# Three edits to a DLRM tower with complex attention: who makes the map low parts, who issues eight stores, and in which order the last stage's head loads

## The chip, the cores and the metric

One NeuronCore of a Trainium2 chip. TensorE (PE) multiplies; VectorE (DVE), ScalarE (ACT) and GpSimd (POOL) work elementwise; SyncE (SP) only issues transfers here. The engines run their own programs and meet at semaphores; sixteen DMA engines serve the queues of SP and of ACT. The metric is the device time of one execution in microseconds, of which the profiled span is all but about 2 us.

## What is computed

```python
e = stack([tbl_n[ids[:, n]] for n in range(4)])            # strengths, 4 x 4 per row, 1024 rows
sr, si = (gelu(ln(x @ W1.T + b1)) @ W2.T + b2  for the real and the imaginary encoder)   # 4 tokens of 512
q, k, v = complex projections of sr, si; mag = sqrt(ar ** 2 + ai ** 2 + 1e-8) / 8
out = softmax(mag) @ v;  attn_r, attn_i = out_r @ Wo_r.T + bo_r, out_i @ Wo_i.T + bo_i
R = einsum('bnd,ned->bne', attn_r, int_Wr) - einsum('bnd,ned->bne', attn_i, int_Wi)
I = einsum('bnd,ned->bne', attn_r, int_Wi) + einsum('bnd,ned->bne', attn_i, int_Wr)
f = cos(phase between the tokens i and j) * strength[..., None]
sup = sum over j of f * (R, I);  sup /= norm(sup)
amp = sqrt(|sup @ meas|^2);  z = gelu(ln(amp @ post_W.T + post_b))
h = relu(concat([z, r_x]) @ W_top1 + b);  h = relu(h @ W_top2 + b);  y = h @ W_top3
```

All is float32. Where precision matters a product is made of three passes over split operands: a = a_hi + a_lo, a_hi the operand rounded to float32r by ACT, a_lo the rest by a subtraction, and a b = a_hi b_hi + a_hi b_lo + a_lo b_hi.

## The kernel before

Four stages follow each other, each a block of one program per engine: `encoders`, `attention`, `interact` and `finish`. At the end of a block each engine drains, and all meet before the next block begins. The edits touch the end of the second, the third, and the head of the fourth.

**attention** works through 8 chunks (CH) of 128 rows in two halves of the heads (hh). For each half ACT copies four results out of PSUM (`take_o`, o_out, L740) and VectorE makes their low parts (`take_o_low`, o_low, L829). SP writes both to the DRAM tensor o_dram: `store_o(c, hh)`, L606, 8 stores of 128 KB of the high part, then 8 of the low part. After the last chunk's projections SP first requests what the next stage starts with (Wo, L634; the first attention outputs, L636; the first maps, L639), then runs `store_o(7, 0)` and `store_o(7, 1)`: 32 stores, the last work of the block. The semaphore o_stored[hh] counts landings.

**interact** has 8 units (UNITS), two halves h of 512 rows for each of 4 tokens n. A unit is four steps j of two output tiles r (24 matmuls a step) that multiply by Wo. ACT takes each tile (`raw_a`, a_raw, L1228, then its high part, L1231), VectorE makes the low parts (`low_a`, L1310) and the sum of both (`sum_a`, L1315), ACT the sum's high part (`high_sum`, L1235). a_raw has two buffers, so PE waits for the a_raw of the step before. Then four tiles m of 36 matmuls multiply with the token's maps (`product`), three real products for one complex. VectorE and ACT turn each into z, unit vectors and flags, which SP stores. The token's maps are three: `maps[:, 0]`, `maps[:, 1] + maps[:, 0]` (`add_maps`, L1302), `maps[:, 1] - maps[:, 0]` (`subtract_maps`, L1298). They are split in units with h = 0: ACT makes high parts 0, 1, 2 before step 0 and behind the sums of steps 0 and 1 (`high_m`, L1223). POOL makes low parts 0 and 1 (L1210) and VectorE low part 2 behind step 2 (`low_m`, L1306). SP's loads of the next maps (L1162) wait for POOL's two.

The last layer's product with r_x is spread over both blocks: 8 X steps of 16 matmuls (`multiply_x_step`, L1069), each with 1.25 MiB of input in one of two buffers (`load_x_step`, L1059 and L1060). ACT requests steps 0 and 1 at the end of `interact`, and PE runs them as its last work there.

**finish**: SP's program requests X steps 2 to 7, the unit planes and flags of a chunk (`load_unit`, 3 MiB, L1076 and L1078), its z (`load_z`, 2 MiB, L1084) and the weights, in the order written in the code, with a wait before each X step q until step q - 2 is done. VectorE works on the chunks ahead of PE (`products`, `flags`, `sums`), PE turns and measures a chunk (`turn_sup`, `measure`, `norm`), then `turn_amp`, `post`, `turn_y`, `top1` to `top3` follow for earlier chunks. VectorE's order in round c is `amplitude(c - 1)`, `sums(c + 1)`, `products(c + 2)`, `statistics`, `flags(c + 2)`, `normalize`. ACT's `first_coefficients(c)` needs the cosines of chunk c, and ACT does them before `measured_squares` of the round.

Of the kernel before, what the change touches and what calls it, by code (L numbers as in the profile page):

```python
# [25 lines left out]
F32 = mybir.dt.float32  # L26
# [5 lines left out]
P = 128  # L32
# [460 lines left out]
def attention(nc, sems, head, qkv_w, qk_bias, v_bias, ids, tables, st, s_dram, wo_w, int_w, o_dram):  # L493
    with ExitStack() as ctx:  # L494
# [93 lines left out]

        @block.sync
        def _(sp):  # L590
# [9 lines left out]
            def store_o(c, hh):  # L600
                for x, src, ready in ((0, o_out, o_set), (1, o_low, o_low_set)):
                    sp.wait_ge(ready, 8 * c + 4 * hh + 4 + CREDIT)
                    for r in range(2):
                        for par in range(2):
                            for d in range(2):
                                sp.dma_start(o_dram[r, x, :, par * HD:(par + 1) * HD, 2 * hh + d, bass.ds(c, 1), :]  # L606
                                             .rearrange("n p c b -> p n (c b)"),
                                             src[r * HD:(r + 1) * HD, hh, 2 * d + par].rearrange("p (n b) -> p n b", b=P)
                                             ).then_inc(o_stored[hh], 16)
# [31 lines left out]
            store_o(CH - 1, 1)  # L641
# [39 lines left out]
        def _(act):  # L681
# [83 lines left out]
            body(CH - 1, True)  # L765

# [262 lines left out]
ZB = 3  # L1029
# [58 lines left out]
def interact(nc, sems, last_head, head, wo_bias, int_w, x_t, topx_w, o_dram, z_dram, u_dram, f_dram):  # L1088
# [4 lines left out]
    with ExitStack() as ctx:  # L1093
# [36 lines left out]
        m_lo_pool = sem("m_lo_pool")  # L1130
# [22 lines left out]
        def _(sp):  # L1153
# [32 lines left out]
            for k, n, h in units:  # L1186
# [4 lines left out]
                for m in range(BT):  # L1191
# [5 lines left out]
                    if m == 0 and h == 0 and n + 1 < N:  # L1197
                        sp.wait_ge(m_lo_pool, 2 * n + 2)
                        for r in range(2):
                            load_w(n + 1, r)  # L1200
# [3 lines left out]
        def _(pool):  # L1204
            pool.memset(ones[:, :], 1.0)
            pool.memset(least[:, :], LEAST * 1e-3).then_inc(made, 1)
            for n in range(N):
                for x in range(2):
                    pool.wait_ge(m_hi_done, 3 * n + x + 1)
                    pool.tensor_tensor(m_lo[:, x, :], maps[:, x, :], m_hi[:, x, :].bitcast(F32),  # L1210
                                       ALU.subtract).then_inc(m_lo_pool, 1)

        @block.scalar
        def _(act):
# [41 lines left out]

            act.wait_ge(small_in, 16)
# [32 lines left out]
            roots(TILES - 1)  # L1290

        @block.vector
        def _(dve):
            def subtract_maps(n):
                for r in range(2):
                    dve.wait_ge(w_in[r], 16 * (n + 1))
                wait(dve, m_lo_dve, n)
# [6 lines left out]
            def low_m(n):  # L1304
                dve.wait_ge(m_hi_done, 3 * n + 3)
                dve.tensor_tensor(m_lo[:, 2, :], maps[:, 2, :], m_hi[:, 2, :].bitcast(F32), ALU.subtract).then_inc(m_lo_dve, 1)  # L1306
# [32 lines left out]
            for k, n, h in units:  # L1339
# [3 lines left out]
                for j in range(DT):  # L1343
# [6 lines left out]
                    if h == 0 and j == 2:  # L1350
                        low_m(n)
# [15 lines left out]
        def _(pe):  # L1367
# [13 lines left out]
            for k, n, h in units:  # L1381
# [11 lines left out]
                for m in range(BT):  # L1393
                    wait(pe, z_set, 2 * (BT * k + m) - 2)
                    if m == 0:
                        pe.wait_ge(a_lo_done, 3 * DT * (k + 1) - 3)
                        for x in range(3):
                            if h == 0 and x < 2:
# [571 lines left out]
```

## Time and profile before

| | |
|---|---|
| median of 3 runs | 3076.24 us (3075.56 to 3079.67) |
| the profiled execution | 3075.17 us, its span 3073.3 |
| PE, share of the span | 95% |
| VectorE, ACT, POOL | 47%, 34%, 26% |
| attention to interact, PE's first matmul | 2240.09 us |
| interact to finish, PE's last matmul of interact ends | 2710.7 us |

Times in the rows are microseconds from the start of the span. A row of a timeline gives start, duration, engine, source line, operation, out<-in and, in brackets, how long the engine stood idle before it and whom it waited for. Matmul durations overlap: the pace is the distance of two starts.

### The profile page before, as it was taken

What the parts mean: (1) busy time and instruction counts of PE and PEld (TensorE: products, weight loads), DVE (VectorE), ACT (ScalarE), POOL (GpSimd) and SP (SyncE); (2) the same over time, 40 slices, a digit from 0 to 9 for tenths busy, and PEclk for the clock granted to TensorE, in tenths of its full rate; (3) what the DMA queues carried; (4) which work ended last, traced back from release to release, by engine and by line L of the source; (5) the groups of instructions that cost most, each with busy time, mean ns of one, the idle gap of its engine ahead of it and who ended that gap; (6) DMA issues with size and microseconds to landing.
All of it is one profiled execution on the core that took longest, in us unless ns stands there. A gap on an engine that the chain in (4) does not pass through costs nothing. (4 is left out here: it accounts for less than half of the span.)

```text
span 3073.3 us, 41624 instructions
## 1 busy us (share of the span) xinstructions
PE 2927.1 (95%) x14816; PEld 2376.7 (77%) x14816; DVE 1454.6 (47%) x1617; ACT 1030.0 (34%) x1315; POOL 801.7 (26%) x338
## 2 busy tenths in 40 slices
PE   8999999999999999999799999999889999979998
PEld 7888788787888878788588888888767877835666
DVE  2125644312114545521244444455557777787970
ACT  3122523323112342421323333344335445412433
POOL 4444444344444444444340000000111011000000
PEclk9999999999999999999899999999989999999999
DMA  4333344544322234445533233332443653576310
GB/s 152 97 95 96 93 128 148 179 138 143 101 96 96 89 103 142 138 137 150 192 84 93 79 91 93 109 106 87 159 158 141 236 185 135 211 296 250 148 48 1
DMA packets 236951, 401.16 MB, mean 131 GB/s; under 512 B 16833, under 2 KB 150977, under 8 KB 227138
## 3 DMA queue, kind: packets, MB, share of 16 engines
q1 hardware_dynamic: 234690, 394.17, 39.3%
q10 hardware_dynamic: 1152, 5.77, 0.6%
q8 instruction: 56, 0.92, 0.1%
q0 software_dynamic: 1024, 0.07, 0.1%
q14 instruction: 29, 0.24, 0.0%
HBM read 289.84 MB, written 110.10 MB: 130 GB/s over the span
## 5 line engine op out<-in xcount | busy, mean ns | idle before, releaser
L208 POOL TENSOR_TENSOR w_lo<-raw,w_hi 128x1024 fp32r<-128x1024 f32 x264 | 656.4, 2486 | 824.5 <-ACT w_hi L224 824.5
L418 PE MATMUL acc<-act_hi,w_hi 128*128 128x512 f32 x1600 | 627.4, 392 | 30.0 <-DVE act_lo L380 13.7
L420 PE MATMUL acc<-act_hi,w_lo 128*128 128x512 f32 x1600 | 624.1, 390 | 0.0
L419 PE MATMUL acc<-act_lo,w_hi 128*128 128x512 f32 x1600 | 624.0, 390 | 0.0
L224 ACT ACTIVATE w_hi<-raw 128x1024 fp32r<-128x1024 f32 x264 | 279.5, 1059 | 911.7 <-PE acc L420 899.6
L418 PEld LDWEIGHTS acc<-act_hi,w_hi 128*128 128x128 f32 x1600 | 301.4, 188 | 98.8 <-issue 16.6
L419 PEld LDWEIGHTS acc<-act_lo,w_hi 128*128 128x128 f32 x1600 | 301.5, 188 | 63.2 <-issue 1.0
L420 PEld LDWEIGHTS acc<-act_hi,w_lo 128*128 128x128 f32 x1600 | 301.4, 188 | 62.8
L910 PE MATMUL proj<-s_hi,wt_hi 128*128 128x512 f32 x512 | 205.5, 401 | 19.5 <-DMA s_lo<-s_scratch 15.5
L328 DVE TENSOR_SCALAR stage<-acc,bias 128x512 fp32r<-128x512 f32 x64 | 47.8, 746 | 366.3 <-PE acc L420 365.8
L661 POOL TENSOR_TENSOR pt<-w_t,mask 128x2048 f32<-128x2048 f32 x16 | 60.4, 3773 | 577.2 <-DVE w_t L861 577.1
L418 PE MATMUL acc<-hid_hi,w_hi 128*128 128x512 f32 x512 | 201.4, 393 | 5.9 <-POOL w_lo L208 5.9
L911 PE MATMUL proj<-s_lo,wt_hi 128*128 128x512 f32 x512 | 201.0, 393 | 0.0
L912 PE MATMUL proj<-s_hi,wt_lo 128*128 128x512 f32 x512 | 200.8, 392 | 0.0
L420 PE MATMUL acc<-hid_hi,w_lo 128*128 128x512 f32 x512 | 199.3, 389 | 0.0
L419 PE MATMUL acc<-hid_lo,w_hi 128*128 128x512 f32 x512 | 199.2, 389 | 0.0
L315 DVE TENSOR_SCALAR y_r<-acc,bias 128x512 f32 x32 | 24.0, 751 | 283.9 <-PE acc L420 283.9
L910 PEld LDWEIGHTS proj<-s_hi,wt_hi 128*128 128x128 f32 x512 | 97.0, 189 | 44.7 <-issue 19.9
L1369 PE MATMUL shared<-head_o_hi,head_wo_hi 128*128 128x512 f32 x256 | 103.0, 402 | 28.6 <-PEq L494 15.0
L1210 POOL TENSOR_TENSOR m_lo<-head_maps,m_hi 128x2048 fp32r<-128x2048 f32 x8 | 37.9, 4731 | 322.0 <-ACT m_hi L1223 322.0
L353 DVE TENSOR_TENSOR sq_total<-sq_total,ln_tmp 128x512 f32<-128x512 f32 x64 | 88.7, 1386 | 66.0 <-ACT ln_tmp L244 64.9
L418 PEld LDWEIGHTS acc<-hid_hi,w_hi 128*128 128x128 f32 x512 | 96.1, 188 | 28.9 <-issue 9.3
(205 smaller groups left out, 4965.3 us busy)
## 6 DMA issues: line engine op xcount, KB each, us to landing
raw<-in_enc_w SPq DMA_DIRECT2D x264, 512.0 KB, 3.5
s_scratch<-stage SPq DMA_DIRECT2D x128, 256.0 KB, 4.4
s_hi<-s_scratch SPq DMA_DIRECT2D x16, 1024.0 KB, 4.8
s_lo<-s_scratch SPq DMA_DIRECT2D x16, 1024.0 KB, 6.8
o_scratch<-o_out SPq DMA_DIRECT2D x128, 128.0 KB, 2.4
o_scratch<-o_low SPq DMA_DIRECT2D x128, 128.0 KB, 2.4
head_o_hi<-o_scratch SPq DMA_DIRECT2D x16, 1024.0 KB, 8.4
head_o_lo<-o_scratch SPq DMA_DIRECT2D x16, 1024.0 KB, 10.4
```

The costliest lines, as they stand in the source:

```text
L208: pool.tensor_tensor(dst, raw[:, u, :], hi.bitcast(F32), ALU.subtract).then_inc(lo_done, 1)
L224: act.activation(dst, raw[:, u, :], ACT.Copy).then_inc(hi_done, 1)
L328: dve.tensor_scalar(hi.bitcast(F32R), acc[u][:, :], b, None, ALU.add).then_inc(hi_staged, 1)
L353: dve.tensor_tensor(sq_total[:, :], sq_total[:, :], ln_tmp[:, u % 2, :], ALU.add).then_inc(sq_added, 1)
L418: pe.matmul(acc[u][:, :], wh, hi[:, kk, :], start=kk == 0, stop=False)
L419: pe.matmul(acc[u][:, :], wh, lo[:, kk, :], start=False, stop=False)
L420: last = pe.matmul(acc[u][:, :], wl, hi[:, kk, :], start=False, stop=kk == KT - 1)
L661: pool.tensor_tensor(pt[:, :, :].rearrange("p a (n b) -> p (a n) b", b=GB), w_t[:, :].unsqueeze(2).broadcast_to([P, R, GB]), mask[:, :].un ...
L910: pe.matmul(out, a_hi, b_hi, start=first, stop=False)
L911: pe.matmul(out, a_hi, b_lo, start=False, stop=False)
L912: return pe.matmul(out, a_lo, b_hi, start=False, stop=last)
L1369: pe.matmul(out, a_h, b_h, start=first, stop=False)
```

## The change

- In `attention`, the eight stores of the last half's high part are taken from SP and issued by ACT, behind its last o_out; ACT begins `interact` with a wait for all stores of that half.
- In `interact`, POOL's low parts go to VectorE: `low_m(n, j)` stands behind the low parts of step j for j = 0, 1, 2. One semaphore counts them, and PE, SP and `subtract_maps` wait for that.
- ACT requests X step 2 as its last work in `interact`. In `finish` SP requests steps 3, 4 and 5 with chunk 1 and z 0 between them, z 1 and the measuring weights later, chunk 2 behind step 6 (before: behind everything), and the post weights behind it, then step 7. The waits for the stores of z, flags and units move up with chunk 2.

```diff
@@ -586,6 +586,15 @@
 
             return i % 4 // 2, i // 4 * 2 + i % 2
 
+        def store_part(engine, c, hh, x, src):
+            for r in range(2):
+                for par in range(2):
+                    for d in range(2):
+                        engine.dma_start(o_dram[r, x, :, par * HD:(par + 1) * HD, 2 * hh + d, bass.ds(c, 1), :]
+                                         .rearrange("n p c b -> p n (c b)"),
+                                         src[r * HD:(r + 1) * HD, hh, 2 * d + par].rearrange("p (n b) -> p n b", b=P)
+                                         ).then_inc(o_stored[hh], 16)
+
         @block.sync
         def _(sp):
 
@@ -598,15 +607,10 @@
                                  s_dram[r, x, bass.ds(c, 1)].rearrange("c p t b -> p (c t b)")).then_inc(s_in[r], 16)
 
             def store_o(c, hh):
-                for x, src, ready in ((0, o_out, o_set), (1, o_low, o_low_set)):
-                    sp.wait_ge(ready, 8 * c + 4 * hh + 4 + CREDIT)
-                    for r in range(2):
-                        for par in range(2):
-                            for d in range(2):
-                                sp.dma_start(o_dram[r, x, :, par * HD:(par + 1) * HD, 2 * hh + d, bass.ds(c, 1), :]
-                                             .rearrange("n p c b -> p n (c b)"),
-                                             src[r * HD:(r + 1) * HD, hh, 2 * d + par].rearrange("p (n b) -> p n b", b=P)
-                                             ).then_inc(o_stored[hh], 16)
+                sp.wait_ge(o_set, 8 * c + 4 * hh + 4 + CREDIT)
+                store_part(sp, c, hh, 0, o_out)
+                sp.wait_ge(o_low_set, 8 * c + 4 * hh + 4 + CREDIT)
+                store_part(sp, c, hh, 1, o_low)
 
 
             load_w(0)
@@ -638,7 +642,8 @@
             for r in range(2):
                 sp.dma_start(head.maps[:, r, :], int_w[r, 0]).then_inc(head.w_in[r], 16)
             store_o(CH - 1, 0)
-            store_o(CH - 1, 1)
+            sp.wait_ge(o_low_set, 8 * CH + CREDIT)
+            store_part(sp, CH - 1, 1, 1, o_low)
 
         @block.gpsimd
         def _(pool):
@@ -763,6 +768,8 @@
             with act.Fori(0, CH - 1) as c:
                 body(c, False)
             body(CH - 1, True)
+            act.wait_ge(o_set, 8 * CH + CREDIT)
+            store_part(act, CH - 1, 1, 0, o_out)
 
         @block.vector
         def _(dve):
@@ -1127,7 +1134,6 @@
         difference = sem("difference")
         summed = sem("summed")
         m_hi_done = sem("m_hi_done")
-        m_lo_pool = sem("m_lo_pool")
         m_lo_dve = sem("m_lo_dve")
         wo_done = sem("wo_done")
         a_raw_set = sem("a_raw_set")
@@ -1195,7 +1201,7 @@
                     store_z(t)
                     store_f(t)
                     if m == 0 and h == 0 and n + 1 < N:
-                        sp.wait_ge(m_lo_pool, 2 * n + 2)
+                        sp.wait_ge(m_lo_dve, 3 * n + 2)
                         for r in range(2):
                             load_w(n + 1, r)
             store_u(TILES - 1)
@@ -1204,11 +1210,6 @@
         def _(pool):
             pool.memset(ones[:, :], 1.0)
             pool.memset(least[:, :], LEAST * 1e-3).then_inc(made, 1)
-            for n in range(N):
-                for x in range(2):
-                    pool.wait_ge(m_hi_done, 3 * n + x + 1)
-                    pool.tensor_tensor(m_lo[:, x, :], maps[:, x, :], m_hi[:, x, :].bitcast(F32),
-                                       ALU.subtract).then_inc(m_lo_pool, 1)
 
         @block.scalar
         def _(act):
@@ -1254,6 +1255,7 @@
                 act.activation(f_out[:, t % 2, :], sq[:, 0, :], ACT.Relu, scale=-1 / LEAST,
                                bias=ones[:, 0:1]).then_inc(root_set, 1)
 
+            act.wait_ge(head.o_stored[1], 256 * (CH + 1))
             act.wait_ge(small_in, 16)
             act.wait_ge(made, 1)
             for k, n, h in units:
@@ -1288,22 +1290,24 @@
             first_term(TILES - 1)
             squares(TILES - 1)
             roots(TILES - 1)
+            act.wait_ge(last_head.x_done, 1)
+            load_x_step(act, last_head, x_t, topx_w, 2)
 
         @block.vector
         def _(dve):
             def subtract_maps(n):
                 for r in range(2):
                     dve.wait_ge(w_in[r], 16 * (n + 1))
-                wait(dve, m_lo_dve, n)
+                wait(dve, m_lo_dve, 3 * n)
                 dve.tensor_tensor(maps[:, 2, :], maps[:, 1, :], maps[:, 0, :], ALU.subtract).then_inc(difference, 1)
 
             def add_maps(n):
                 dve.wait_ge(difference, n + 1)
                 dve.tensor_tensor(maps[:, 1, :], maps[:, 1, :], maps[:, 0, :], ALU.add).then_inc(summed, 1)
 
-            def low_m(n):
-                dve.wait_ge(m_hi_done, 3 * n + 3)
-                dve.tensor_tensor(m_lo[:, 2, :], maps[:, 2, :], m_hi[:, 2, :].bitcast(F32), ALU.subtract).then_inc(m_lo_dve, 1)
+            def low_m(n, x):
+                dve.wait_ge(m_hi_done, 3 * n + x + 1)
+                dve.tensor_tensor(m_lo[:, x, :], maps[:, x, :], m_hi[:, x, :].bitcast(F32), ALU.subtract).then_inc(m_lo_dve, 1)
 
             def low_a(k, j, i, x, src):
                 dve.wait_ge(a_hi_done, 3 * (DT * k + j) + i + 1)
@@ -1347,8 +1351,8 @@
                     sum_a(k, j)
                     low_a(k, j, 1, 1, a_raw[:, j % 2, 1, :])
                     low_a(k, j, 2, 0, a_sum[:, :])
-                    if h == 0 and j == 2:
-                        low_m(n)
+                    if h == 0 and j < 3:
+                        low_m(n, j)
                     if h == 1 and n + 1 < N and j == 1:
                         subtract_maps(n + 1)
                     if h == 1 and n + 1 < N and j == 2:
@@ -1395,10 +1399,8 @@
                     if m == 0:
                         pe.wait_ge(a_lo_done, 3 * DT * (k + 1) - 3)
                         for x in range(3):
-                            if h == 0 and x < 2:
-                                pe.wait_ge(m_lo_pool, 2 * n + x + 1)
-                            elif h == 0:
-                                pe.wait_ge(m_lo_dve, n + 1)
+                            if h == 0:
+                                pe.wait_ge(m_lo_dve, 3 * n + x + 1)
                             product(m, x, range(DT - 1))
                         pe.wait_ge(a_lo_done, 3 * DT * (k + 1))
                         for x in range(3):
@@ -1529,20 +1531,28 @@
                 sp.wait_ge(x_step_done, q - 1)
                 load_x_step(sp, last_head, x_t, topx_w, q)
 
-            load_step(2)
+            TILES = CH * N
+            load_step(3)
             load_unit(sp, last_head, u_dram, f_dram, 1)
-            load_step(3)
             load_z(sp, last_head, z_dram, 0)
+            load_step(4)
+            load_step(5)
+            sp.dma_start(x_bias[:, :], topx_b).then_inc(post_in, 16)
             load_z(sp, last_head, z_dram, 1)
-            sp.dma_start(x_bias[:, :], topx_b).then_inc(post_in, 16)
             for r in range(2):
                 sp.dma_start(mw[:, r, :], meas_w[r]).then_inc(meas_in, 16)
-                load_step(4 + r)
+            for b in range(ZB):
+                sp.wait_ge(last_head.z_stored[b], 16 * len(range(b, TILES, ZB)))
+            for b in range(2):
+                sp.wait_ge(last_head.f_stored[b], 16 * TILES // 2)
+            sp.wait_ge(last_head.u_stored, 16 * TILES)
+            load_step(6)
+            sp.wait_ge(cos_set, 1)
+            load_unit(sp, last_head, u_dram, f_dram, 2)
             sp.dma_start(pw[:, :], post_w).then_inc(post_in, 16)
             sp.dma_start(bias[:, :, :], post_b.partition_broadcast(P)).then_inc(post_in, 16)
             sp.dma_start(gb[:, :, :], post_gb).then_inc(post_in, 16)
-            for q in range(6, STEPS):
-                load_step(q)
+            load_step(7)
             sp.dma_start(w1[:, :], top1_w).then_inc(top_in, 16)
             sp.dma_start(w2[:, :, :], top2_w).then_inc(top_in, 16)
             sp.dma_start(w3[:, :], top3_w).then_inc(top_in, 16)
@@ -1551,15 +1561,10 @@
                 for t in range(XT):
                     chunks = slice(h * HB // P, (h + 1) * HB // P)
                     sp.dma_start(hx[:, chunks, t, :], hx_dram[h, :, t, :].rearrange("p (c b) -> p c b", b=P)).then_inc(top_in, 16)
-            TILES = CH * N
-            for b in range(ZB):
-                sp.wait_ge(last_head.z_stored[b], 16 * len(range(b, TILES, ZB)))
-            for b in range(2):
-                sp.wait_ge(last_head.f_stored[b], 16 * TILES // 2)
-            sp.wait_ge(last_head.u_stored, 16 * TILES)
             for c in range(2, CH):
-                sp.wait_ge(cos_set, c - 1)
-                load_unit(sp, last_head, u_dram, f_dram, c)
+                if c > 2:
+                    sp.wait_ge(cos_set, c - 1)
+                    load_unit(sp, last_head, u_dram, f_dram, c)
                 sp.wait_ge(sup_turned, c - 1)
                 load_z(sp, last_head, z_dram, c)
             sp.wait_ge(y_copied, CH)
```

## Rows read from the trace of the kernel before

**Rows 1.** Waits, PE only, 2239 to 2775: line waited for, total us, times, longest.
```profile
PE shared L1069 <- DMA last_xw<-in_topx_w: 17.9, 3, 9.7
PE shared L1369 <- ACT a_raw L1228: 13.5, 7, 2.6
```

**Rows 2.** Timeline of SP, 2150 to 2240: first and last of four groups of stores.
```profile
2210.23 12.74 SPq L606 DMA_DIRECT2D o_scratch<-o_out  x8
...
2233.95 5.29 SPq L606 DMA_DIRECT2D o_scratch<-o_low  x8
```

**Rows 3.** The end of the attention block by its source line: ns, start.
```profile
L494 ACTq DRAIN  x1: 1116/1116/1116, 2225.1 to 2225.1; - x1
...
L494 SPq DRAIN  x1: 368/368/368, 2239.3 to 2239.3; - x1
```

**Rows 4.** Timeline of PE, start of the interaction stage.
```profile
2240.09 0.77 PE L1369 MATMUL shared<-head_o_hi,head_wo_hi 128*128 128x512 f32 x1 [15.01 <-PEq L494]
...
2255.11 0.39 PE L1370 MATMUL shared<-head_o_lo,head_wo_hi 128*128 128x512 f32 x1
...
2258.51 0.39 PE L1370 MATMUL shared<-head_o_lo,head_wo_hi 128*128 128x512 f32 x1
...
2261.70 0.50 PE L1369 MATMUL shared<-head_o_hi,head_wo_hi 128*128 128x512 f32 x1 [2.58 <-ACT a_raw L1228]
```

**Rows 5.** Timelines of POOL, VectorE and ACT, the same stretch.
```profile
2252.84 4.62 POOL L1210 TENSOR_TENSOR m_lo<-head_maps,m_hi 128x2048 fp32r<-128x2048 f32 x1 [3.70 <-ACT m_hi L1223]
...
2254.04 3.97 DVE L1310 TENSOR_TENSOR a_lo<-a_raw,a_hi 128x512 fp32r<-128x512 f32 x1 [2.35 <-ACT a_hi L1231]
...
2258.65 0.63 ACT L1235 ACTIVATE a_hi<-a_sum 128x512 fp32r<-128x512 f32 x1 [3.40 <-DVE a_sum L1315]
```

**Rows 6.** Timeline of PE, 2660 to 2780: X steps 0 and 1, step 2, steps 4 to 7.
```profile
2696.83 13.89 PE L1069 MATMUL shared<-last_x,last_xw 128*128 128x512 f32 x32
2716.63 8.55 PE L1069 MATMUL shared<-last_x,last_xw 128*128 128x512 f32 x16 [5.91 <-DMA last_xw<-in_topx_w]
...
2744.32 30.65 PE L1069 MATMUL shared<-last_x,last_xw 128*128 128x512 f32 x64 [9.74 <-DMA last_xw<-in_topx_w]
```

**Rows 7.** Timeline of VectorE, start of products(2).
```profile
2782.57 3.50 DVE L1685 TENSOR_TENSOR part<-last_unit 128x1536 f32<-128x1536 f32 x3 [13.88 <-DMA last_flag<-f_scratch]
```

**Rows 8.** Timelines of VectorE and PE, first amp and second turn_amp.
```profile
2803.76 0.69 DVE L1730 TENSOR_TENSOR amp<-m_sq 128x512 f32<-128x512 f32 x1 [3.69 <-ACT m_sq L1603]
...
2838.62 0.76 PE L1808 MATMUL ampp<-ident,amp 128*128 128x128 f32 x4 [4.29 <-ACT amp L1607]
```

**Rows 9.** Chain that ended last, in order of time: start, us.
```profile
2797.85 1.68 PE small L1800 x16
...
2840.23 4.71 PE shared L1817 x8
...
2875.79 3.67 PE shared L1817 x8
...
2910.32 3.67 PE shared L1817 x8
```

**Rows 10.** Timelines of ACT and SP, two issues that overlap.
```profile
2686.09 0.47 ACTq L1060 DMA_DIRECT2D last_xw<-in_topx_w  x1
2686.34 0.33 SPq L1176 DMA_DIRECT2D f_scratch<-f_out  x1
```

**Rows 11.** Windows: us, busy PE, PEld, DVE, ACT, POOL; PEclk, DMA share, GB/s.
```profile
2228.00:2240.00 12.00, 0.00 (x0) 0.00 (x0) 0.00 (x0) 0.00 (x0) 0.10 (x2) 0.50 0.85 193
...
2240.00:2710.00 470.00, 456.37 (x1951) 369.79 (x1952) 345.00 (x300) 219.57 (x301) 37.88 (x9) 0.99 0.49 178
...
2711.00:2717.00 6.00, 0.37 (x1) 0.37 (x2) 5.96 (x5) 0.00 (x0) 1.88 (x4) 0.93 0.84 303
2717.00:2728.00 11.00, 8.73 (x18) 3.48 (x18) 10.93 (x9) 0.00 (x0) 0.00 (x0) 0.89 1.02 428
```

**Rows 12.** Groups by line and form: busy us, mean ns.
```profile
L1306 DVE TENSOR_TENSOR m_lo<-head_maps,m_hi 128x2048 fp32r<-128x2048 f32 x4 | 9.1, 2286 | 0.0
```

## The prediction

> **What bounds the kernel now.** I read the busy shares of the page first: TensorE 95% of the span, so what can be gained is the time in which it idles or runs at half clock. Next the waits of PE from the start of the interaction stage to the end of the X steps that open the last stage, because all three edits act there: 13.5 us in seven waits for a_raw, 17.9 us in three for topx_w [rows 1]. The first matmul of the interaction stage carries a third, 15.01 us at the stage change [rows 4]. Then each in its place, by the timelines.
>
> Stage change out of attention: the last engine is SP. It begins 32 stores of attention output at 2210.23, in groups of 8, and the last group runs 2233.95 to 2239.24. Its DRAIN is at 2239.3, ACT's is over at 2226.2, and PE starts at 2240.09 [rows 2 to 4]. This edge is paced by the issuing of stores.
>
> Interaction stage: 8 units of 96 + 144 matmuls, 1920 in all. At full pace they start 0.2267 us apart (2255.11 to 2258.51, 15 steps). The stage runs from 2240.09 to 2696.83, 456.7 us, against 1920 x 0.2267 = 435.3 [rows 4, 6]. Of the 21.4 us lost, 2.5 lie in the first 55 steps (15.0 us to 2255.11 against 12.5): the matmuls right behind the long idle time run at the 1.2 GHz level. The other 18.9 are the seven stalls, 13.5 us idle and 5.4 of slow matmuls behind them. All seven (one in unit 0, two in each of units 2, 4, 6) fall where a map is split. In unit 0 the cause can be read: Pool's low part runs 2252.84 to 2257.46; a VectorE subtraction of 0.69 us by its kind starts at 2254.04 and ends at 2258.01, just behind Pool's. ACT's copy of the sum waits 3.40 us for it, then comes a 1.9 us map copy, only then a_raw, and PE has waited 2.58 us [rows 4, 5]. Pool holds VectorE up while both read SBUF.
>
> Last stage: PE itself opens it, when X step 1 ends at 2710.7; call B = 2710.9. X step 2 is only then requested and starts at 2716.63, step 4 at 2744.32, then 64 matmuls run through to 2774.97 [rows 6]. VectorE ends its second chunk at 2768.7 and waits 13.88 us for the planes of chunk 2 [rows 7]. It is late from there: amp of chunk 0 at 2803.76, and PE waits 4.29 us for the next at 2838.62 [rows 8]. From then on the chain of waits is PE alone, 34.53 us a chunk (2875.79 to 2910.32) [rows 9]. So the end is PE's, and what is won before 2838 reaches it.
>
> **The change, part by part. (1) Eight high stores go from SP to ACT.** SP's last group begins 5.3 us after the third, 2228.7, which needs o_low; with the third group gone, the low group stands there and ends at 2233.95, DRAIN 0.4, barrier about 2234.5. ACT issues its 8 behind its last o_out: 2226.2 + 8 x 0.66 (SP's price, 5.29/8) = 2231.5, DRAIN 1.1, 2232.7: before SP. Gain 5.3 [rows 2, 3]. ACT's new wait for the landing of all stores stands before its map copy. Stores keep the DMA engines busy to 0.85 at 193 GB/s [rows 11], so they can take 227 GB/s, 0.58 us a store; 19 are unissued at 2226.3, so they have landed by 2237.3, say 2239 with the latency. Queued behind the wait are a map copy (1.9, to 2241) and a_raw (0.7); PE wants this a_raw when its first two tiles are done, 2234.8 + 8 = 2242.8. It costs nothing; landing later than 2240 would show.
>
> **(2) VectorE makes all low parts.** Removed: 8 Pool subtractions of 4.6 us. Added on VectorE: 8 of 2.29, 18.3 us in a stage of 470 in which it was busy 345 [rows 5, 11, 12], part of which was being held up (3.3 us in the one row shown). Whom does it delay? Call T the end of PE's second tile of a step j; the next such end is T + 5.44 (24 x 0.2267). ACT makes a_raw by T + 0.7, VectorE the sum by T + 1.4, ACT its copy by T + 2.1 and the map copy by T + 4.0, the next a_raw by T + 4.7; PE wants it at T + 5.44. The margin is 0.7 us, which Pool's 4.6 us ate. VectorE has the step's low parts at T + 2.8, the map's at T + 5.1, and is next asked for at T + 5.3, and for a sum at T + 6.1. So the map's subtraction fills a hole. PE reads the third low part 18 matmuls (4.1 us) into the product; SP's loads of the next maps hang on the second, made 10 us before. Cost nothing, and all seven stalls go: gain 18.9. The cover is this hole of 2.5 us; without it each of 8 would cost 2.29.
>
> **(3) Order of loads.** ACT requests step 2 when step 0 ends, 2703.8 (2696.83 + 13.89/2), behind its last root; old step 2 took 5.7 us from request to first matmul, so it is there when the barrier opens, starts B + 0.4, ends B + 7.5. Step 3 lands at B + 5.7, runs to B + 14.4. From here the DMA engines decide: 303 GB/s in the first 6 us, 428 when full [rows 11]; I take 0.42 MB/us. Requests in order, cumulative MB: step 3 1.31, chunk 1 4.46, z 6.55, step 4 7.87, step 5 9.18, z 11.3, mw 13.4, step 6 14.7, chunk 2 17.8, pw and bias 19.1, step 7 20.45. None comes after the queue is empty (step 4 is asked for at B + 7.5, 5 at 14.4, 6 at 28.5, 7 at 35.4). Step 4 lands at 6 + (7.87 - 1.82)/0.42 = B + 20.4, step 6 at 36.7, step 7 at 50.4. The same sum for the old step 4 (12.3 MB) gives B + 31.0, and it was B + 33.4, so I add 2: step 7 at B + 52.4. Then 16 matmuls, 6.9 us, and 1.0 for slow ones (old step 2, after 5.91 us of waiting, took 8.55; old step 4, after 9.74, lost 2.9): end of X at B + 60.3, was 64.1: gain 3.8 [rows 6]. The 3.1 MB of chunk 2 ahead of step 7 are what this part pays: 7.5 us.
>
> What they buy: chunk 2 is there by B + 46, VectorE's second chunk ends at B + 57.8 as before and runs on. amp of chunk 0 then no longer waits for chunk 2's cosines but for PE's norm, which ended at 2799.53, 24.6 after X [rows 9]; it starts 25.0 after X instead of 28.8. The 34.86 us from there to turn_amp(1) stay: 59.9 after X instead of 63.6, gain 3.7 [rows 8]. PE gets there at 59.3, so it waits 0.6 instead of 4.29, and the slow post behind it (4.71, later 3.67) is gone: gain 1.0 [rows 9].
>
> **Sum.** 5.3 + 18.9 + 3.8 + 3.7 + 1.0 = 32.7. The profiled execution took 3075.17 (its span 3073.3): 3042.5. The median of the runs lies 1.1 above it and its lowest 0.4; I say 3042.5.
>
> **Rivals.** A: stores issued by two engines go one after another. Then 19 x 0.66 follow from 2226.3, the last ends at 2238.8, and part 1 brings 0.4: 3047.4. Against it: an issue of ACT's at 2686.09 (0.47) and one of SP's at 2686.34 (0.33) overlap, each of its usual length [rows 10]; that is thin. The Trainium skill (Perfetto Trace Analysis, DMA Instruction — HWDGE) says that the generator of descriptors is locked for exclusive use by one instruction. Chance 0.15.
> B: the head of the last stage moves data more slowly than at its peak. Until old step 4 the mean was 12.3/33.4 = 0.369 MB/us: step 7 at B + 55.4, part 3's first gain falls to 0.3: 3046. At 0.303 throughout: step 7 at B + 67.5, X ends 12 us later than before: 3058. Midway, 0.336: step 7 at B + 60.9, X ends 5.2 late: 3075.2 - 24.2 + 5.2 - 4.7 = 3051.5. For it: small pieces (bias, gb) ahead of step 7; against: the 428. Chance 0.12.
> C: the stalls are ACT's order (the map copy before a_raw), not Pool. They remain: 3061.4. Against: the 3.97 us subtraction, and ACT's 3.40 us wait for what it delays. Chance 0.05.
> D, slower: VectorE becomes the bound of the interaction stage. A step of its with a low part is 4 x 0.69 + 2.29 = 5.05 us, 5.7 where power falls in; once a step passes 5.44 + 0.7, the low part stands on the path. If all 8 do and the stalls stay: 3075.2 + 18.3 - 5.3 - 8.5 = 3079.7. Chance 0.03.
>
> **How the numbers follow.** Forecast 0.65, A 0.15, B 0.12, C 0.05, D 0.03. The forecast's own ends: no added latency and no slow matmuls in steps 4 and 7, and 3 us more for what PE's waits hide, 3036.5; 0.369 MB/us, 3046. With A and most of B the range is 3036.5 to 3051.5. Faster means by over 0.2%, 6 us, about what a measurement here tells from no change: forecast, A, B, C, less a little for what I haven't seen, 0.94; same 0.03, slower 0.03.
>
> **What would show it.** PE's first matmul of the interaction stage 5.3 us earlier, ACT's store issues at 0.6 to 0.7; no PE wait for a_raw; no VectorE subtraction of 3 or 4 us, 12 map low parts of 2.29; step 2 within 1 us of the barrier; step 7 at B + 50 to 54; no VectorE wait for chunk 2; PE's wait at turn_amp(1) under 1 us, then 34.53 us a chunk. It is wrong if ACT's issues take over 1 us, if a_raw is still waited for, or if step 7 lands after B + 56.

## The result, and the profile after

The changed kernel takes **3050.3 us** (3048.58 to 3053.43, 4 runs) beside 3076.96 (3075.56 to 3079.67, 4 runs) of the kernel before: ratio 0.9919, interval 0.9906 to 0.9932. Between the medians lie 26.7 us; forecast were 32.7, down to 3042.5. Its profiled execution took 3048.58, span 3046.8.

The start of the stage change drifts between executions, also of one kernel: SP's first Wo request came at 2203.15 and at 2200.22 in two executions of the kernel of e4 and e12 below, and between 2197.5 and 2203.2 over all. That says nothing about the edits. So the stages are compared from marks of their own: Wo, that request; B, VectorE's first product of the last stage; "end of X", the start of PE's first matmul behind the X steps; "end", the end of the span.

| us | Wo to PE | PE to first X | B to end of X | B to amp 0 | B to turn_amp(1) | turn_amp(1) to end | Wo to end |
|---|---|---|---|---|---|---|---|
| before | 41.7 | 456.7 | 63.8 | 92.7 | 127.6 | 234.7 | 874.9 |
| after | 39.1 | 437.4 | 63.0 | 88.2 | 123.0 | 233.9 | 847.7 |
| forecast gain | 5.3 | 18.9 | 3.8 | | 7.5 | 1.0 | 32.7 |
| measured | 2.6 | 19.3 | 0.8 | 4.6 | 4.6 | 0.8 | 27.3 |

(The columns from B contain each other: of the 7.5 and the 4.6, 3.8 and 0.8 are the end of X.)

**Stage change.** Timelines of SP and ACT, kernel after, against [rows 2]:

```profile
2223.54 13.86 SPq L593 DMA_DIRECT2D o_scratch<-o_low  x16
2227.07 7.55 ACTq L593 DMA_DIRECT2D o_scratch<-o_out  x8
```

The drains, by their source line (ns, start), PE's first matmul, and windows with the columns of [rows 11], against [rows 3, 4, 11]:

```profile
L494 ACTq DRAIN  x1: 396/396/396, 2234.7 to 2234.7; - x1
L494 SPq DRAIN  x1: 370/370/370, 2237.5 to 2237.5; - x1
```

```profile
2238.25 0.77 PE L1373 MATMUL shared<-head_o_hi,head_wo_hi 128*128 128x512 f32 x1 [12.31 <-PEq L494]
```

```profile
2227.00:2238.00 11.00, 0.00 (x0) 0.00 (x0) 1.05 (x1) 0.05 (x1) 0.00 (x0) 0.59 0.96 234
```

The 24 stores cost 0.87 (SP) and 0.94 us (ACT) each on average, not 0.66. The DMA engines are now full, 0.96 at 234 GB/s where it was 0.85 at 193. The averages hide an order. SP's first six and last two of these stores, by their source line (ns min/median/max), both without an issue of ACT's beside them for all or nearly all of their time:

```profile
L593 SPq DMA_DIRECT2D o_scratch<-o_low x6: 610/622/633, 2223.5 to 2226.9; - x6
L593 SPq DMA_DIRECT2D o_scratch<-o_low x2: 1225/1250/1274, 2234.9 to 2236.1; - x2
```

The issues run ahead of the engines at first; the last ones are slow although nothing is issued beside them, with the engines at 0.96 and 238 GB/s (2234.6 to 2237.4). Up to 2229.8 the two engines' issues also overlap at nearly their old length (ACT's four 0.62 to 0.83, SP's three beside them 0.60 to 0.67).

**Interaction stage and X steps.** Waits of PE, 2238 to 2757, against [rows 1]; then VectorE's timeline around the first low part, against [rows 5]:

```profile
PE shared L1076 <- DMA last_xw<-in_topx_w: 16.7, 3, 8.9
PE shared L1373 <- PEq L494: 12.3, 1, 12.3
PE shared L1076 <- PEq L1100: 0.3, 1, 0.3
```

```profile
2248.20 0.69 DVE L1314 TENSOR_TENSOR a_lo<-a_sum,a_hi 128x512 fp32r<-128x512 f32 x1
2248.80 2.28 DVE L1310 TENSOR_TENSOR m_lo<-head_maps,m_hi 128x2048 fp32r<-128x2048 f32 x1
2251.24 0.69 DVE L1314 TENSOR_TENSOR a_lo<-a_raw,a_hi 128x512 fp32r<-128x512 f32 x1 [0.15 <-ACT a_hi L1232]
```

No wait for a_raw is left, and no subtraction of a_lo is held up: 0.69 us each.

**Last stage.** Timeline of PE; two of SP's requests (chunk 2, then step 7); windows. Against [rows 6, 11]:

```profile
2689.86 13.97 PE L1076 MATMUL shared<-last_x,last_xw 128*128 128x512 f32 x32 [0.32 <-PEq L1100]
2712.73 16.17 PE L1076 MATMUL shared<-last_x,last_xw 128*128 128x512 f32 x32 [8.90 <-DMA last_xw<-in_topx_w]
2729.16 7.13 PE L1076 MATMUL shared<-last_x,last_xw 128*128 128x512 f32 x16 [0.26 <-DMA last_xw<-in_topx_w]
2743.89 9.09 PE L1076 MATMUL shared<-last_x,last_xw 128*128 128x512 f32 x16 [7.59 <-DMA last_xw<-in_topx_w]
```

```profile
2723.45 0.43 SPq L1083 DMA_DIRECT2D last_unit<-u_scratch  x1
...
2728.94 0.81 SPq L1066 DMA_DIRECT2D last_x<-in_x_t  x2
```

```profile
2695.00:2704.00 9.00, 8.83 (x21) 3.61 (x19) 8.93 (x10) 0.00 (x0) 0.00 (x0) 1.00 0.98 410
2704.00:2712.00 8.00, 0.00 (x0) 0.00 (x0) 7.89 (x5) 2.93 (x4) 0.00 (x0) 0.68 0.98 405
2712.00:2729.00 17.00, 16.17 (x32) 6.80 (x32) 16.90 (x17) 0.00 (x0) 0.00 (x0) 0.85 1.02 404
2729.00:2744.00 15.00, 7.25 (x17) 3.07 (x17) 11.90 (x13) 2.93 (x4) 0.00 (x0) 0.90 1.01 396
2744.00:2753.00 9.00, 9.00 (x18) 3.99 (x19) 9.00 (x7) 0.00 (x0) 0.00 (x0) 0.79 0.68 200
```

Steps 2 and 3 run through from B on, step 4 starts at B + 22.9, step 7 at B + 54.0, 15 us after its request, behind chunk 2. While its matmuls run the granted clock is 0.79. PE at turn_amp(1), against [rows 8]:

```profile
2812.88 0.63 PE L1813 MATMUL ampp<-ident,amp 128*128 128x128 f32 x4 [0.55 <-ACT amp L1612]
```

### The profile page after: what moved, and what is told of

It reads as the page before. It is cut to its first block and busy times, and to the rows that moved or that the text cites. A ratio compares the mean times of both kernels' runs of the same rounds, so it can differ in the third digit from the quotient of the medians.

```text
span 3046.8 us, 41625 instructions
## 1 busy us (share of the span) xinstructions
PE 2920.7 (96%) x14816; PEld 2374.7 (78%) x14816; DVE 1450.1 (48%) x1625; ACT 1030.6 (34%) x1315; POOL 763.9 (25%) x330
## 3 DMA queue, kind: packets, MB, share of 16 engines
q1 hardware_dynamic: 232082, 391.81, 39.2%
## 5 line engine op out<-in xcount | busy, mean ns | idle before, releaser
L917 PE MATMUL proj<-s_hi,wt_hi 128*128 128x512 f32 x512 | 205.5, 401 | 19.3 <-DMA s_lo<-s_scratch 15.4
L1334 DVE RECIPROCAL root<-root 128x512 f32<-128x512 f32 x32 | 107.2, 3351 | 20.3 <-ACT root L1254 20.3
L1795 PE MATMUL shared<-mw,sup_t 128*128 128x512 f32 x256 | 113.9, 595 | 1.8 <-ACT sup_t L1599 1.8
```

The source lines that it names most:

```text
L917: pe.matmul(out, a_hi, b_hi, start=first, stop=False)
L1334: dve.reciprocal(root[:, :], root[:, :]).then_inc(root_inverse, 1)
L1795: last = pe.matmul(mea[r][:, :], sup_t[:, a, k * P:(k + 1) * P], mw[:, w, k * D:(k + 1) * D], start=x == 0 and k == 0, stop=x == 1 and k = ...
```

## The experiments

### One part at a time

Each puts one part of the change into the kernel before: e1 the low parts, e2 the stores with ACT's wait, e3 the order of loads with ACT's request of step 2.

```diff
 e1:  - pool.tensor_tensor(m_lo[:, x, :], ...)     + low_m(n, j) for j < 3
 e2:  - store_o(CH - 1, 1)       + store_part(sp, CH - 1, 1, 1, o_low); store_part(act, CH - 1, 1, 0, o_out)
 e3:  + load_x_step(act, last_head, x_t, topx_w, 2)     and SP's program of finish as in the change
```

> Only part 2 of the change: VectorE makes all map low parts; the stores and the loads are those of before. Theory (Pool's low parts hold VectorE up, and that costs PE seven stalls): the interaction stage, from PE's first matmul to the first X step, shrinks from 456.7 us to 437.4 as in the changed kernel, no PE wait for a_raw; all of it reaches the end: span 3073.3 - 19.3 = 3054, time about 3056 to 3057. Rival (part of these 19 us comes from the other edits, say from an earlier start that changes how transfers meet): more than 440 us between the two matmuls, and a time above 3060.

> Only part 1: ACT issues the last eight high stores and waits for the stores of that half in the next stage. Theory E (the DMA engines are full at this edge: 0.96 of their time at 234 GB/s in the changed kernel, 19 stores of 131 KB take 11 us however they are issued): barrier and PE's first matmul 2 to 3 us earlier than before relative to the loads of Wo, ACT's and SP's issues 0.8 to 0.95 us each while both issue, against 0.66; time 3074 to 3075. My forecast of 5.3 us would need issues of 0.66. Nothing else moves.

> Only part 3: the order of loads at the head of the last stage, with X step 2 requested by ACT. From the changed kernel: X ends 0.8 us earlier relative to the stage's start, the first amp starts 25 us after X instead of 28.8, 0.8 us more behind it: in sum 5.3 us, time 3071 to 3072. Step 7 lands 54 us after the stage's start. If the part lives on the others, its share here would be under 3 us.

Measured: e1 3059.6 us (3056 to 3057 expected), ratio 0.9943 (0.9926 to 0.996); its interaction stage 437.8, with 19.0 us gone there. e2 3075.1, ratio 1.0001 (0.9992 to 1.0011), so no difference in the whole, and 2.5 us less from Wo to PE (39.2), which in 3075 is within that interval. ACT's eight issues took 7.67 us. e3 3071.3, ratio 0.9991 (0.9981 to 1.0001); X ends at B + 63.8 as before (0.8 earlier was expected), amp 0 and turn_amp(1) come 3.7 earlier, the rest is 0.7 shorter: 4.4. By stages the parts add up: 19.0 + 2.5 + 4.4 = 25.9 of the 27.3. Only e1's is large enough to be told from no change in the whole; e1 took 2.0 us more behind turn_amp(1) than the kernel before (236.7 us against 234.7). Half of it lies in the 8 post matmuls behind PE's wait of 4.23 us, which took 5.74 us and not 4.71; why they were slower there stays open.

### Step 7 ahead of chunk 2

On the changed kernel:

```diff
             load_step(6)
-            sp.wait_ge(cos_set, 1)
-            load_unit(sp, last_head, u_dram, f_dram, 2)
             ...
             load_step(7)
+            sp.wait_ge(cos_set, 1)
+            load_unit(sp, last_head, u_dram, f_dram, 2)
```

> The changed kernel with one thing moved: the planes and flags of chunk 2 (3.1 MB) are requested behind X step 7, not ahead of it. Theory (X ends late because step 7 queues behind chunk 2 in full DMA engines): step 7 lands about 46 us after the stage's start (now 54.2), PE runs steps 6 and 7 without a wait, X ends at about 53 instead of 63.3. Chunk 2 lands at about 54, VectorE asks for it at 57.8, so it doesn't wait. From there VectorE's cosines of chunk 2 (74.9, then ACT's coefficients to 78) set amp of chunk 0: at 79 to 80 instead of 88.4. Span 3046.8 - 9 = 3038, time about 3041. Rival (VectorE or ACT holds amp back anyway, or chunk 2 now lands after 58): less than 4 us gained.

Measured 3037.8 us (3036.5 to 3042.9), ratio 0.9876 (0.986 to 0.9893). Timeline of PE and the start of VectorE's products(2), this kernel:

```profile
2717.69 15.83 PE L1076 MATMUL shared<-last_x,last_xw 128*128 128x512 f32 x32 [9.51 <-DMA last_xw<-in_topx_w]
2734.05 14.05 PE L1076 MATMUL shared<-last_x,last_xw 128*128 128x512 f32 x32 [0.53 <-DMA last_xw<-in_topx_w]
2747.94 3.73 PE L1782 MATMUL turn_r<-ident,last_z 128*128 128x128 f32 x32
```

```profile
2751.77 3.49 DVE L1690 TENSOR_TENSOR part<-last_unit 128x1536 f32<-128x1536 f32 x3
```

X ends at B + 53.7 instead of 63.0, and everything behind follows: amp 0 at B + 78.9, turn_amp(1) at B + 113.8, 9.2 earlier. Chunk 2, requested at B + 40.7, still costs VectorE no wait. The 3.1 MB ahead of step 7 thus cost 9.2 us of the critical path and bought nothing. The 9.2 are from the stages of the two traces; beside the kernel before, the ratio went from 0.9919 to 0.9876.

### What a store's issue costs

e5: the last 16 low stores move 8 rows instead of 64, so the DMA engines are not full. The scratch holds a filler in place of the other rows: these low parts do not enter the result. e10 is e5 with SP's 16 held back until ACT's eight have landed.

```diff
 e5:  - store_part(sp, CH - 1, hh, 1, o_low)      + store_few(sp, CH - 1, hh, 1, o_low)   # par * HD:par * HD + 8
 e10: + sp.wait_ge(o_stored[1], 256 * CH + 128)   ahead of both store_few
```

> The changed kernel, but SP's last 16 low stores copy 8 partitions each instead of 64, so an eighth of the bytes and pieces, and the same number of issues; the rest of the last chunk's low part in DRAM is filled ahead of time with other data, so its results lack a true low part. Theory E (full DMA engines slow the issues): with the engines no longer full at this edge ACT's eight issues take 0.6 to 0.66 us each although SP issues at the same time, they end 5.0 to 5.3 us after they begin instead of 7.55 us, and PE starts 4 to 5 us earlier relative to the loads of Wo. Theory L (two engines' issues exclude each other): wherever SP's issues overlap them, ACT's take 0.6 plus an issue of SP's, about 1 us, and their eight still take 7 us or more.

> As e5_light_low_stores, but SP begins its 16 light low stores only when ACT's eight high stores have landed, so ACT issues alone. Theory 'two engines' issues take turns in part': ACT's eight take 0.60 to 0.70 us each, 5.0 to 5.6 in all (6.95 in e5). Theory 'an issue of this kind by ACT costs 0.87 by itself': again about 7 us. SP's light issues, alone too, 0.28 to 0.35 each. The stage change itself comes some 4 to 6 us later than in e5, and nothing else is to be read from its time. The last chunk's low part of the attention output is not written, save for 8 rows of each store, so this kernel leaves out part of the computation's input to the next stage.

The issues by their source line (ns min/median/max), kernel after, e5 and e10 in this order, with windows of the last two. Of e5 ACT's last issue, SP's first eight, which no issue of ACT's overlaps, and the three of its second eight that took longest stand there too:

```profile
L593 ACTq DMA_DIRECT2D o_scratch<-o_out x8: 619/832/1350, 2227.1 to 2233.8; - x8
```

```profile
L594 ACTq DMA_DIRECT2D o_scratch<-o_out x8: 615/767/1144, 2231.0 to 2236.9; - x8
L594 ACTq DMA_DIRECT2D o_scratch<-o_out x1: 1062/1062/1062, 2236.9 to 2236.9; - x1
L603 SPq DMA_DIRECT2D o_scratch<-o_low x8: 301/303/552, 2226.9 to 2229.6; - x8
L603 SPq DMA_DIRECT2D o_scratch<-o_low x3: 764/1017/1112, 2233.1 to 2235.3; - x3
```

```profile
2228.00:2238.00 10.00, 1.30 (x10) 0.97 (x8) 2.76 (x3) 2.15 (x2) 0.00 (x0) 0.78 0.56 121
```

```profile
L594 ACTq DMA_DIRECT2D o_scratch<-o_out x8: 615/646/747, 2227.1 to 2231.9; - x8
L603 SPq DMA_DIRECT2D o_scratch<-o_low x16: 293/301/364, 2234.5 to 2239.7; - x16
```

```profile
2227.00:2232.50 5.50, 0.00 (x0) 0.00 (x0) 1.05 (x1) 0.05 (x1) 0.00 (x0) 0.67 0.63 141
```

Alone, ACT's eight take 5.46 us; beside SP's light ones 6.95, with the engines at 0.56; in the changed kernel 7.55. SP's second eight, which ran beside ACT's, took 4.76 us in all, against 2.7 for eight of them in e10. So issues on two engines do hold each other up, ACT's by some 1.5 us over eight and SP's by 2, but they do not go strictly in turn. Three pairs took 0.76 to 1.14 us each, near the length of both one after the other (0.65 + 0.30); the pairs before and behind them overlapped at their own lengths; and ACT's last took 1.06 with SP's all done, so that part of the 1.5 is no turn. What delays them there stays open.

Expected for e5, if only full engines mattered, were 5.0 to 5.3 us for ACT's eight and a start of PE 4 to 5 us earlier than in the change. The eight took 6.95, and PE started 2.9 us earlier (36.2 us from Wo, 5.6 less than before). That this is near the 5.3 of the forecast does not confirm the forecast's path: SP's sixteen are short in e5, and the barrier waits for ACT's last issue, which ends at 2237.9. e5 shows that the bytes of the stores are part of the limit. How the slower issues of the change divide between full engines and mutual hold-up is not separated for the pairs; SP's last two, 1.25 us with nothing beside them, are at least no taking of turns.

### Maps behind the stores

```diff
-            for r in range(2):
-                sp.dma_start(head.maps[:, r, :], int_w[r, 0]).then_inc(head.w_in[r], 16)
             store_o(CH - 1, 0)
             sp.wait_ge(o_low_set, 8 * CH + CREDIT)
             store_part(sp, CH - 1, 1, 1, o_low)
+            for r in range(2): ... the same two loads
```

> The changed kernel with the first maps (2 MiB of loads) requested behind the last stores and not ahead of them. Theory 'the edge is bound by the DMA engines': they have 8.4 MB of loads and 32 stores to move between the first Wo request and the barrier; with the maps behind the stores the last store lands about 3.5 to 5 us earlier as seen from the Wo request, so the first interaction matmul comes 34 to 36 us after it (39.1 in the changed kernel). The maps then land just before or behind the barrier, ACT's first map copy starts later, and PE waits at most 1 to 2 us more for a_raw. Theory 'issuing takes its time whatever the engines do': stores still take 0.87 to 0.94 each, the edge gains under 1 us. Stages behind the first unit as in the changed kernel.

Measured: 39.4 us from Wo to PE, nothing gained, and 3.8 us lost in the stage behind it. Windows, VectorE's last o_low and PE's wait, this kernel:

```profile
2220.00:2225.00 5.00, 3.88 (x24) 3.50 (x24) 3.12 (x3) 2.73 (x3) 0.00 (x0) 0.82 0.88 209
2225.00:2230.00 5.00, 0.74 (x7) 0.55 (x5) 2.11 (x2) 1.58 (x2) 0.00 (x0) 0.86 0.31 70
2230.00:2235.00 5.00, 0.00 (x0) 0.00 (x0) 0.00 (x0) 0.00 (x0) 0.00 (x0) 0.50 0.95 228
```

```profile
2226.88 1.05 DVE L836 TENSOR_TENSOR o_low<-avp,o_out 128x512 fp32r<-128x512 f32 x1 [0.28 <-ACT o_out L745]
```

```profile
2248.24 0.50 PE L1373 MATMUL shared<-head_o_hi,head_wo_hi 128*128 128x512 f32 x1 [2.23 <-ACT a_raw L1229]
```

What SP did behind the stores, from its timeline:

```profile
2236.05 1.90 SPq L646 DMA_DIRECT2D head_maps<-in_int_w  x2
```

Both theories missed what bounds the edge next. With the maps out of the way the earlier stores are through by 2225, and the engines drop to 0.31: the last 16 stores need the last o_out and o_low, which end at 2226.85 and 2227.93. From 2230 they run at 228 GB/s until the barrier. SP's last store issue ends at Wo + 36.9, 1.4 us earlier than in the change (38.3), and the two map requests, which now stand there, take 1.90 us and spend that. The gain expected from a bare sum of megabytes was not there, because the last sixteen could not start sooner and the requests themselves moved onto the path.

### What holds VectorE up in the interaction stage

e6 puts, in unit 0 of the changed kernel, two Pool operations at the moments of the removed ones, on tiles that nobody needs; e7 the same with a memset; e8 makes each map low part twice.

```diff
 e6: + pool.tensor_tensor(z_out[:, 0:2]..., wo_hi[:, 0, :].bitcast(F32), wo_hi[:, 1, :].bitcast(F32), ALU.subtract)
 e7: + pool.memset(z_out[:, 0:2]..., 0.0)
 e8: + dve.tensor_tensor(m_lo[:, x, :], maps[:, x, :], m_hi[:, x, :].bitcast(F32), ALU.subtract)   # ahead of the same
```

> The changed kernel, and in unit 0 of the interaction stage Pool makes two subtractions of the size of a map's low part from two operands in SBUF at the moments at which it made low parts 0 and 1 before. Their result goes into a z buffer that is free then, and nobody waits for it before the first z. Theory (Pool's operation holds VectorE's subtraction of two SBUF operands until its own end): one or two of VectorE's a_lo subtractions in unit 0 take 3 to 4 us again, and PE waits 2 to 3 us for a_raw once, with slow matmuls behind it: about 4 us lost in unit 0, none in the others. Rival C (ACT's order of map copies made the stalls, and VectorE's own low parts cured them by another way): no long subtraction, no PE wait.

> As the kernel before in this list, with Pool only writing: two memsets of 2048 elements a partition into the free z buffer at the same moments. If it is Pool's reading of SBUF that holds VectorE up, VectorE's subtractions stay at 0.69 us and PE has no wait; if any Pool operation does it, they are stretched by up to the memset's length.

> The changed kernel with each of VectorE's 12 map low parts made twice: how near is rival D, VectorE as the bound of the interaction stage? Theory of the 0.7 us margin: a step with a low part now asks 4 x 0.69 + 2 x 2.29 + 0.1 = 7.4 us of VectorE, over the 5.44 us of PE's step. The next sum comes about 2 us later than it could, the sum's and map's copies too, and a_raw of the next tile is 1 to 1.5 us late: PE waits about 1 us at steps 1 and 2 of each of the four units, with 0.5 us of slow matmuls: in all 8 to 12 us, not 27 (12 x 2.29). Rival: VectorE has far more room, under 2 us lost.

Timelines of POOL, VectorE, ACT, and PE's waits over the stage, e6:

```profile
2254.97 5.51 POOL L1218 TENSOR_TENSOR z_out<-head_wo_hi 128x2048 f32<-128x2048 f32 x1 [3.71 <-ACT m_hi L1231]
```

```profile
2253.73 2.29 DVE L1319 TENSOR_TENSOR m_lo<-head_maps,m_hi 128x2048 fp32r<-128x2048 f32 x1
2256.16 4.87 DVE L1323 TENSOR_TENSOR a_lo<-a_raw,a_hi 128x512 fp32r<-128x512 f32 x1
```

```profile
2261.66 0.63 ACT L1243 ACTIVATE a_hi<-a_sum 128x512 fp32r<-128x512 f32 x1 [4.29 <-DVE a_sum L1328]
```

```profile
PE shared L1382 <- ACT a_raw L1236: 3.5, 1, 3.5
```

POOL and VectorE of e7, the same moment:

```profile
2253.09 1.83 POOL L1218 MEMSET z_out<- 128x2048 f32 x1 [6.37 <-ACT m_hi L1230]
```

```profile
2254.31 0.69 DVE L1322 TENSOR_TENSOR a_lo<-a_raw,a_hi 128x512 fp32r<-128x512 f32 x1
```

In e6 the subtraction of 0.69 us ends at 2261.03, 0.55 behind Pool's, and the same chain as before runs through ACT's wait to PE. The stage takes 444.4, 7.0 us more, all in unit 0: 3.5 of waiting and as much of slow matmuls, where about 4 were expected. e7 costs nothing (437.3). So it is Pool's subtraction of two tiles in SBUF that holds VectorE, and not Pool's being busy; the order of ACT's work (rival C) was the same in all three. Whether a Pool operation that reads one tile would do the same, no run shows.

PE's waits over the stage, e8:

```profile
PE shared L1376 <- ACT a_raw L1230: 3.3, 4, 0.9
PE shared L1376 <- DVE a_lo L1317: 1.0, 4, 0.3
PE kps L1376 <- DVE m_lo L1313: 0.5, 3, 0.2
```

The doubled low parts cost 9.0 us (446.4) for 27.4 us of added VectorE work: once a step of VectorE's is full, PE pays, as rival D said, but one low part a step stays below that.

### Both edits, and e4's kernel again

> e4_step7_first and e9_maps_late together: if the maps behind the stores gain 3 to 5 us at the edge, this takes 3033 to 3035 us; if they gain nothing or PE waits for them, 3037 to 3040. Ratio to the kernel before 0.986 to 0.988.

> The same kernel as e4_step7_first, for a comparison with e11_both in the same session: 3037 to 3038 us, ratio to the kernel before 0.9876.

e11 took 3042.9 us, ratio 0.9894 (0.9878 to 0.9911), e12 3039.4, ratio 0.9884 (0.9867 to 0.99). Both came out above what was expected (3037 to 3040 at most, and 3037 to 3038). The intervals overlap; the stages tell them apart: interaction 441.6 against 437.4, the 4 us of late maps. e4's kernel is the best here; it was 1.2% below the kernel before both times, and from Wo to the end it took 837.9 and 837.6 us, where the change took 847.7.

e5 to e10 were executed once each (3049.7, 3059.7, 3051.6, 3061.4, 3051.8 and 3051.8 us), so only their stages are read, not their times.

## Why the prediction was right or wrong

The change is worth 26.7 us between the medians, not 32.7. The 3050.3 us lie inside the range of 3036.5 to 3051.5, in part by luck: the upper part of the range was drawn for rivals A and B, and neither is what happened as it was written. Part 1 brought 2.6 us, neither 5.3 nor A's 0.4, and the loads of part 3 moved at a rate between the forecast's and B's.

**Part 2, right.** 18.9 forecast, 19.3 measured; all seven waits went. e6 and e7 show the cause, e8 how near D is. The unseen margin of 0.7 us a step held. The 5.4 us of "slow matmuls behind them" are not spread over all seven waits: 1.9 us each lie behind the long waits of units 0 and 4, and next to nothing behind those of units 2 and 6. PE of before, unit 2, and windows behind the long waits of units 2 and 4:

```profile
2376.40 0.50 PE L1369 MATMUL shared<-head_o_hi,head_wo_hi 128*128 128x512 f32 x1 [2.55 <-ACT a_raw L1228]
```

```profile
2376.40:2380.00 3.60, 3.60 (x16) 2.99 (x17) 2.90 (x5) 3.45 (x6) 0.00 (x0) 1.00 0.00 0
2489.40:2494.00 4.60, 4.54 (x13) 3.60 (x14) 3.83 (x5) 3.75 (x8) 0.00 (x0) 0.65 0.00 0
```

**Part 1, wrong in size.** The step that failed is "ACT issues its 8 behind its last o_out: 2226.2 + 8 x 0.66", with SP's low group ending at 2233.95. I had worked out from 0.58 us a store that they land by 2237.3, and used that for ACT's wait alone; the issue was priced as if it could run ahead of the engines for all 24 stores. It did so for the first few only (0.62 us each); SP's last two cost 1.25, its last issue ended at 2237.4, and the barrier opened there. The term is 2.6, not 5.3. Rival A's mechanism exists (e5 against e10, 0.19 us an issue of ACT's), but full turns would have left 0.4. The trace of before had a number to see the size by: going from 193 GB/s to the 227 I allowed myself saves 19 x (0.66 - 0.58) = 1.5 us. The engines then moved 234, and the 2.6 are nearer to that than to 5.3. The Trainium skill (Perfetto Trace Analysis, DMA Instruction — HWDGE) has the generator locked by one instruction at a time. This case agrees with it in part: the three pairs of e5 at 0.76 to 1.14 us look like it, the pairs that overlapped at their own lengths do not, and over ACT's eight it was worth at most 1.5 us.

**Part 3, first gain wrong in size.** The step that failed is "Step 7 at B + 52.4. Then 16 matmuls, 6.9 us, and 1.0 for slow ones". Step 4 was near (B + 22.9 for 22.4, the 20.4 with the 2 added), but step 7 came at B + 54.0, since the head moved 396 to 410 GB/s from B + 5 on and not 420 (at the mean of 403 the forecast's own sum gives 6 + 18.63/0.403 = 52.2, and 54.2 with the 2 added), and its matmuls behind 7.59 us of idle PE took 9.09 at a granted clock of 0.79, where 0.50 is the 1.2 GHz level and 1.00 the 2.4. 1.6 + 1.2 leave 0.8 to 1.0 of the 3.8. That the term was thin was plain from its own text: chunk 2's 7.5 us were named as the price, and e4 shows that they were worth nothing in exchange, because VectorE's need for chunk 2 comes at B + 57.6 and not before. Rival B is thus partly in the result: the mean up to step 7 was 20.45/54.0 = 0.379 MB/us, between the 0.390 that B + 52.4 implies and B's 0.369. B's own sums hold 0.5 us more of slow matmuls than the forecast's without saying so: at B + 55.4 the forecast's 6.9 and 1.0 leave a gain of 0.8, not 0.3.

**Part 3, second and third gain, right.** From the end of X's last matmul, 2752.98, which is the forecast's mark and 0.17 behind the table's, amp 0 is 25.0 (25.0 forecast), turn_amp(1) 59.9 (59.9), PE's wait there 0.55 (0.6), the gain behind 0.8 (1.0), then 34.53 us a chunk.

By stage: -2.7 + 0.4 - 2.9 - 0.2 = -5.4 against the 32.7. The rest of the 7.8 between forecast and median is no part of the edits: the stage change began 0.8 later in the profiled execution than in that of before, and the profiled execution was the fastest run, 1.7 below the median.

## What to carry to other kernels

When stores are spread over two issuing engines, price them by the DMA engines too: take the rate at which the share would reach 1, and the later of the two ends sets the barrier. Also ask when the last data exist. For each load in a queue compare when its reader needs it with what the load behind it then costs; here 3 MB for which a request 17 us ahead of its reader is early enough stood before the last load that PE waited for. And take a Pool operation that reads two SBUF tiles off the path of short VectorE operations, even where Pool is idle anyway and VectorE the busier.

## What was not expected of the hardware

- The output stores (pieces of 512 bytes) fill the DMA engines at 228 to 234 GB/s (share 0.95 and 0.96), the loads of the last stage at 396 to 410 (0.98 to 1.02).
- The clock of TensorE did not follow the length of a wait: behind waits of 2.58 and 2.57 us in the kernel before the granted clock was 0.60 and 0.65 over the next 4.3 and 4.6 us, behind 2.55 and 2.52 it was 1.00, and behind one of 2.23 in e9 0.69 (2250 to 2254).
- An issue of the same store took 0.65 us (median) with ACT alone, 0.77 beside light issues of SP, 0.83 with SP and full engines; two of SP's alone, behind a full stretch, took 1.23 and 1.27.
- Pool's subtraction of 128x2048 held a VectorE subtraction of 0.69 us for up to 4.87, but VectorE's own of 2.29 that had begun 1.24 before Pool's kept its length. Pool's took 5.51 there and 4.62 in [rows 5].
